# A fused convolution, scan and attention kernel: where the wide weights are awaited, how a bank is opened, who works beside the first B/C set, and the order of the tail

### Which function is being tuned?

```python
# x: (16, 32, 16, 16)
# 1. deformable 3x3 convolution: offsets, bilinear samples, products, batch norm, SiLU
off = conv2d(x, offset_w) + offset_b
sampled = bilinear_gather(x, py + dy, px + dx)            # 9 taps
y = einsum('ncphw,ocp->nohw', sampled, deform_w)
x1 = silu((y - mean) * gamma * rsqrt(var + eps) + beta)
# 2. selective scans: four directions (ss2d) and one sequence (mamba), 8 states each
xc = silu(dwconv(xi))
dtr, B, C = split(proj(xc));  dt = softplus(dt_w @ dtr + dt_b)
h = h * exp(dt * A) + dt * B * x_t;   ys = sum(h * C) + D * x
f_illum = (layernorm(sum of four ys) * silu(z)) @ out_w.T
f_refl  = (ys_mamba * silu(z_mamba)) @ m_out_w.T
x2 = (1 - E0) * f_illum + E0 * f_refl + x1                # E0 = sigmoid(illum_w x1)
# 3. two self-attentions one after the other, 256 positions, per image
out = gamma * softmax(q.T k) v + x
```

### What does the change do?

- TensorE no longer waits for the wide weights (`WIDE`) ahead of the gather loop, but at the matmul that reads them. GpSimd's and ScalarE's own waits stay.
- The bank of the direct taps is opened by tap 7 itself (`start` true on its first products); the matmul that adds `YG` comes after tap 7.
- The x-hats of tap 8 are issued after the hats of tap 7, its y-hats after the gather of tap 6. The small matmuls of `step_weights` go behind the loop, one warming matmul is there instead of two, and ScalarE copies `WDT` behind the two `X1P` halves.
- GpSimd starts `step_inputs(0)` only after `bc_first`; VectorE's `high_part(1)` goes behind `inputs_of(0)`.
- GpSimd no longer adds the two halves of unit 8 (`HCS`); TensorE sums the two states of unit 8 as those of every other unit. The variance matmul stands ahead of `spread_c` of unit 9. The matmul of `G` into the bank `B_F` stands ahead of the wait for `GM`.

The diff, without the declarations:

```diff
...
             pool.wait_ge(xc_ready, 1)
+            pool.wait_ge(bc_first, 1)
             step_inputs(0)
...
             pool.wait_ge(um_ready, 1)
-            pool.wait_ge(hc_ready, SS_UNITS + 1)
-            pool.tensor_tensor(HCS[:, :], HC[:, SS_UNITS % 2, 0, :], HC[:, SS_UNITS % 2, 1, :], ALU.add).then_inc(hcs_ready, 1)
             for a in range(2):
...
             def gather_direct(t):
+                if t == TURNED:
+                    pe.wait_ge(abs_ready, CHUNKS)
                 pe.wait_ge(m_ready, t + 1)
                 for ch in range(NC2):
                     for h in range(SH):
                         for b in range(NB):
                             at = HALF * h + C * b
                             mm = pe.matmul(bank(B_X1)[at:at + C, 0:L], Z[:, b, ch, t * C:(t + 1) * C],
-                                           MB[:, t % M_RING, ch, b * L:(b + 1) * L], start=False,
+                                           MB[:, t % M_RING, ch, b * L:(b + 1) * L],
+                                           start=(t == TURNED and ch == 0),
                                            stop=(t == K2 - 1 and ch == NC2 - 1), skip_group_check=True)
...
             pe.wait_ge(z_ready, 2)
-            pe.wait_ge(ld_wide, 16)
             for t in range(K2):
                 if t < TURNED:
                     gather(t)
                 else:
-                    if t == TURNED:
-                        step_weights()
-                        pe.wait_ge(yg_ready, 1)
-                        pe.wait_ge(abs_ready, CHUNKS)
-                        pe.matmul(bank(B_X1)[:, 0:L], WIDE[:, W_SUMCH, :], YG[:, :], start=True, stop=False,
-                                  skip_group_check=True)
                     gather_direct(t)
-                if t + 3 < K2:
+                if t == TURNED:
+                    pe.wait_ge(ld_wide, 16)
+                    pe.wait_ge(yg_ready, 1)
+                    pe.matmul(bank(B_X1)[:, 0:L], WIDE[:, W_SUMCH, :], YG[:, :], start=False, stop=False, skip_group_check=True)
+                if t + 3 < K2 - 1:
                     hats(t + 3)
-            keep_warm(2)
+                if t + 4 == K2 - 1:
+                    pe.wait_ge(hi_ready, K2)
+                    pe.wait_ge(lo_ready, K2)
+                    x_hats(K2 - 1)
+                if t == TURNED - 1:
+                    y_hats(K2 - 1)
+            step_weights()
+            keep_warm(1)
             pe.wait_ge(cw_ready, 2)
...
                     spread_b(n + 2)
+                if n == SS_UNITS:
+                    pe.wait_ge(sq_ready, 1)
+                    pe.wait_ge(da_ready, SS_UNITS)
+                    pe.matmul(bank(B_VAR)[:, 0:L], SMALLW[:, S_ONES, :], SQ[0:HALF, :], start=True, stop=True)\
+                        .then_inc(var_done, 1)
                 if n + 1 < UNITS:
...
                     low_rank(NG, XM).then_inc(mdt_done, 1)
-                if n == SS_UNITS:
-                    pe.wait_ge(sq_ready, 1)
-                    pe.wait_ge(da_ready, SS_UNITS)
-                    pe.matmul(bank(B_VAR)[:, 0:L], SMALLW[:, S_ONES, :], SQ[0:HALF, :], start=True, stop=True)\
-                        .then_inc(var_done, 1)
-                    pe.wait_ge(hcs_ready, 1)
-                    pe.matmul(bank(B_YM)[:, 0:L], WIDE[:, W_SUMH, :], HCS[:, :], start=False, stop=False)\
-                        .then_inc(ysum_done, 1)
-                else:
-                    if n == COL_UNITS:
-                        pe.wait_ge(dcenter_ready, 1)
-                        pe.wait_ge(yk_ready, 1)
-                        pe.matmul(bank(B_YS)[:, 0:L], DCENTER[:, :], XC[0:HALF, :], start=True, stop=False)
-                        pe.matmul(bank(B_YS)[:, 0:L], WIDE[:, W_ID, :], YK[:, :], start=False, stop=False)
-                    sum_states(n)
+                if n == COL_UNITS:
+                    pe.wait_ge(dcenter_ready, 1)
+                    pe.wait_ge(yk_ready, 1)
+                    pe.matmul(bank(B_YS)[:, 0:L], DCENTER[:, :], XC[0:HALF, :], start=True, stop=False)
+                    pe.matmul(bank(B_YS)[:, 0:L], WIDE[:, W_ID, :], YK[:, :], start=False, stop=False)
+                sum_states(n)
                 if n == 0:
...
             pe.matmul(qk, FW[:, FW_OUT:FW_OUT + P], G[:, :], start=False, stop=False)
+            pe.matmul(bank(B_F)[:, 0:L], SMALLW[:, S_OUTW, :], G[0:HALF, :], start=False, stop=False)
             pe.wait_ge(gm_ready, 1)
             pe.matmul(qk, FW[:, FW_MOUT:FW_MOUT + P], GM[:, :], start=False, stop=True).then_inc(qk_done, 1)
-            pe.matmul(bank(B_F)[:, 0:L], SMALLW[:, S_OUTW, :], G[0:HALF, :], start=False, stop=False)
             pe.matmul(bank(B_F)[:, 0:L], SMALLW[:, S_MOUTW, :], GM[0:HALF, :], start=False, stop=True)\
...
             act.activation(YG[:, :], bank(B_GATHER)[:, 0:L], ACT.Copy).then_inc(yg_ready, 1)
-            act.wait_ge(wdt_done, 1)
-            act.activation(WDT[:, :, :], bank(B_WDT)[0:HALF, 0:3 * P].rearrange("p (i m) -> p i m", i=3), ACT.Copy)\
-                .then_inc(wdt_ready, 1)
             act.wait_ge(pads_zero, 2)
...
                                bias=BNT[rows, :], scale=BNS[rows, :]).then_inc(x1_ready, 1)
+            act.wait_ge(wdt_done, 1)
+            act.activation(WDT[:, :, :], bank(B_WDT)[0:HALF, 0:3 * P].rearrange("p (i m) -> p i m", i=3), ACT.Copy)\
+                .then_inc(wdt_ready, 1)
             act.wait_ge(conv_done, 1)
...
             dve.tensor_tensor(BC[96:P, 0, :], BCR[96:P, 0, :], BC[96:P, 0, :], ALU.subtract).then_inc(bc_first, 1)
-            high_part(1)
             def inputs_of(n):
...
             inputs_of(0)
+            high_part(1)
             rest_part(1)
...
```

More of the change, by code:

```diff
@@ L155, in build @@
         FW = sb("FW", [P, NFW])
-        HCS = sb("HCS", [P, L])
         NBQ = sb("NBQ", [HALF, 2])
@@ L214, in build @@
         (warm_ready, nbq_ready, qk_done, q_ready, k_ready, v_done, v_ready, s_done, min_ready, exp_ready,
-         fold_done, fold_ready, ones_ready, wv_ready, hcs_ready, rc_ready, share_pool, share_dve, turned, pt_act, pt_dve, av_done, xo_ready, out_done) = sems(
+         fold_done, fold_ready, ones_ready, wv_ready, rc_ready, share_pool, share_dve, turned, pt_act, pt_dve, av_done, xo_ready, out_done) = sems(
             "warm_ready nbq_ready qk_done q_ready k_ready v_done v_ready s_done min_ready exp_ready "
-            "fold_done fold_ready ones_ready wv_ready hcs_ready rc_ready share_pool share_dve turned pt_act pt_dve av_done xo_ready out_done")
+            "fold_done fold_ready ones_ready wv_ready rc_ready share_pool share_dve turned pt_act pt_dve av_done xo_ready out_done")
         def window(ky, kx, rows=P):
```

### What does the profiler show before the change?

One profiled execution on the slowest core, in us unless ns is written; L12 is line 12 of the kernel. 1 busy time (PEld: TensorE's weight loads), 2 busy tenths in 40 slices (PEclk: granted clock), 3 DMA queues, 4 the chain that ended last, 5 costly groups with the idle time before them and its releaser, 6 DMA issues.

```text
span 83.2 us, 1306 instructions; the slowest of 8 cores (81.8 to 83.2 us)
## 1 busy us (share of the span) xinstructions
PE 72.5 (87%) x432; PEld 43.5 (52%) x432; DVE 59.1 (71%) x110; ACT 46.4 (56%) x100; POOL 37.6 (45%) x54
## 2 busy tenths in 40 slices
PE   5989987599999999999888999999597998896760
PEld 2235852343546377676655676666253565564420
DVE  4347899055985067999999999994899439638730
ACT  2469799347354226996999867605514048526600
POOL 6000059874996033437139999999106002202300
PEclk9999999759999999999999999999999999999999
DMA  1889999500000000000000000000000000000001
GB/s 35 194 219 273 292 214 233 85 8 0 0 0 4 0 0 0 0 4 0 8 0 0 0 4 0 0 0 0 8 0 0 0 0 0 0 0 0 0 0 32
DMA packets 1942, 3.35 MB, mean 40 GB/s; under 512 B 688, under 2 KB 1488, under 8 KB 1808
## 3 DMA queue, kind: packets, MB, share of 16 engines
q1 hardware_dynamic: 1744, 3.22, 15.5%
q10 hardware_dynamic: 192, 0.06, 0.4%
HBM read 3.21 MB, written 0.07 MB: 39 GB/s over the span
## 4 chain that ended last, share of the span: by engine, by line
PE 33%; POOL 25%; DVE 15%; issue 12%; ACT 5%; DMA 5%; POOLq 1%; DVEq 0%; ACTq 0%
DMA COLS<-in_cols 5%; PE PSUM L508 5%; PE PSUM L480 4%; POOL BC L350 3%; PE PSUM L820 3%; PE PSUM L471 3%; PE PSUM L777 3%; POOL AB L317 2%; PE PSUM L497 2%; DVE MN L1170 2%; POOL DT L410 2%; POOL DTT L406 2%; POOL HCS L417 2%; PE PSUM L578 2%; POOL DTS L401 2%
## 5 line engine op out<-in xcount | busy, mean ns | idle before, releaser
L1064 DVE TENSOR_TENSOR MB<-PSUM,WX 128x1024 f32<-128x1024 f32 x9 | 11.0, 1225 | 4.0 <-PE PSUM L480 3.2
L1120 DVE TENSOR_TENSOR_SCAN HST<-DA,DBX 128x512 f32<-128x512 f32 x10 | 12.2, 1224 | 0.0
L618 PE MATMUL PSUM<-HC,WIDE 128*128 128x256 f32 x36 | 9.4, 382 | 0.0
L307 POOL TENSOR_TENSOR HS<-AB,HS 64x256 f16<-64x256 f32 x7 | 4.6, 671 | 9.5 <-DVE HS L1055 9.3
L854 ACT ACTIVATE WX<-PSUM 128x512 f32<-128x512 f32 x9 | 5.4, 597 | 5.8 <-PE PSUM L471 5.8
L596 PE MATMUL PSUM<-BC,SELBC 128*128 128x256 bf16 x40 | 6.7, 275 | 1.9 <-DVE DBX L1106 0.8
L1106 DVE TENSOR_TENSOR DBX<-PSUM,U 128x512 f32<-128x512 f32 x10 | 6.8, 678 | 1.8 <-POOL U L413 1.4
L422 POOL TENSOR_SCALAR PN<-PB,RC,COLS 128x256 f32<-128x256 f32 x4 | 2.2, 551 | 12.0 <-DVE RC L1176 12.0
L618 PEld LDWEIGHTS PSUM<-HC,WIDE 128*128 128x128 f32 x36 | 6.3, 190 | 1.0 <-issue 0.3
L924 ACT ACTIVATE DA<-PSUM,ANEG 128x255 f32<-128x255 f32 x16 | 6.5, 472 | 0.1
L480 PE MATMUL PSUM<-HS,SELXY 128*128 128x256 f16 x36 | 6.3, 306 | 0.0
(11 more groups left out here) (203 smaller groups left out, 162.5 us busy)
## 6 DMA issues: line engine op xcount, KB each, us to landing
WIDE<-in_wide SPq DMA_DIRECT2D x1, 1216.0 KB, 9.3
SMALLW<-in_small SPq DMA_DIRECT2D x1, 416.0 KB, 10.7
SELBC<-in_selbc SPq DMA_DIRECT2D x1, 256.0 KB, 11.1
FIRST<-in_first SPq DMA_DIRECT2D x1, 252.0 KB, 3.9
SELXY<-in_selxy SPq DMA_DIRECT2D x1, 192.0 KB, 4.8
SELPH<-in_selph SPq DMA_DIRECT2D x1, 192.0 KB, 4.9
ATT<-in_att SPq DMA_DIRECT2D x1, 192.0 KB, 10.9
EARLY<-in_early SPq DMA_DIRECT2D x1, 96.0 KB, 3.9
```

The lines of the kernel that those rows point to most:

```text
L618: mm = pe.matmul(to, WIDE[:, W_SUMC if g < NG else W_SUMH, :], scan_order(HC[:, n % 2, j, :], g), start=(n == 0 and j == 0), stop=last)
L1064: dve.tensor_tensor(MB[:, t % M_RING, :, :], bank(HAT_BANKS[t % 2] + 1, 2).rearrange("p (c n) -> p c n", c=NC2), WX[:, t % 2, :].unsqueeze ...
L1120: dve.tensor_tensor_scan(HST[:, i, :, :].rearrange("p s n -> p (s n)"), DA[:, n % DA_RING, :, :].rearrange("p s n -> p (s n)"), DBX[:, i, ...
```

### How fast was the old version?

| what | value |
|---|---|
| time, median of 3 runs | 84.57 us (84.41 to 84.66) |
| the profiled execution's own time | 84.97 us |
| its span on the slowest core | 83.2 us (81.8 to 83.2 over the cores) |
| busy: TensorE, VectorE, ScalarE, GpSimd | 87%, 71%, 56%, 45% of the span |
| mean granted clock of TensorE | 0.968 to 1.000 over the cores |
| chain that ended last | PE 33%, POOL 25%, DVE 15%, issue 12%, ACT 5%, DMA 5% |

### What was expected?

Where the change acts, the prediction took the kernel to be a chain of handovers between TensorE, VectorE and GpSimd. Its terms, 0.7 + 0.5 + 0.5 = 1.7 us, gave 82.9 us, range 82.2 to 84.0.

### What happened to the run time?

Run time went down by 0.76%.

| | before | after |
|---|---|---|
| time, ratio with 95% interval | 1 | 0.9924 (0.9895 to 0.9954), 0.64 us of 84.52 |
| the profiled execution's own time | 84.97 us | 83.79 us |
| its span on the slowest core | 83.2 us | 82.0 us |
| GpSimd busy, instructions | 37.6 us, 54 | 35.9 us, 53 |
| TensorE busy, matmul instructions | 72.5 us, 432 | 71.7 us, 433 |

The kernel became 0.64 us faster, where 1.7 us were forecast. The ratio leaves out 9 of the 16 runs of the changed kernel, in which one core had its clock lowered for longer (mean 0.959) and which took 85.06 to 85.34 us; over all 16 runs of each the medians are 84.52 us before and 85.07 us after, so the gain holds only where the clock was not lowered for longer.

A forecast was written before the change was run, and what follows sets the result against it.

The forecast's parts named there:

- Gather stage: Around the last MB: tap 7 and YG's sum run beside it, only tap 8 is left behind; net 0.7 us.
- First B/C set: VectorE's path to the first scan: the last subtraction, without GpSimd beside it, falls from 0.90 us towards 0.43; gain 0.5 us.
- moving the next high part only reorders: On VectorE's path to the first scan: placing the next set's high part later was given no gain or cost.
- Tail: Behind the scans: state sums end 0.4 us earlier without HCS, G's other product fills a wait; together 0.5 us.
- fills the wait for GM instead of delaying the scores: In the tail on TensorE: G's product into the other bank, up to 0.70 us, runs while GM is awaited.
- be lost to other waits: Over the whole kernel: parts of the forecast gain may vanish in other waits, the reason given for the range.
- The way to slower: Thinner TensorE work around the last MB lowers the clock; convolution and first spreads take twice as long: 85.9 us; slower 0.06.

### Why the forecast gain came out at less than half

The forecast was 1.7 us, in three terms; 0.64 us were measured (ratio 0.9924, 0.9895 to 0.9954). The main cause: two of the three terms were given back by two reorderings of the same change, because both VectorE's next step and the scores were waiting for TensorE's queue. Undoing both moves took the stretch from the first MB (product of hats) to the last row minimum of the attentions from 63.58 to 62.70 us, against 64.14 before. This is shown in the stages; in the time of the slowest core it is not, as the one run with both moves undone and no core's clock lowered for longer took 83.53 us, beside 83.50 to 84.17 for the changed kernel.

**Gather stage, forecast 0.7 us: the step held, at 0.6 us.** The bank of the direct taps was forecast full 1.0 us sooner, of which 0.3 us would be lost in front of the convolution. From the last MB to X1P the kernel took 1.52 us instead of 2.50, the convolution stage lost 0.22 us, and the MB train 0.1 to 0.2, as the last y-hats came late (the last MB waited 0.29 us for them). Two sizes inside the sum were off and nearly cancel: 0.35 us had been allowed for the y-hats, and tap 8 had been taken to start as soon as the last MB was there, but started 0.30 us later, behind the sum with YG. With this part of the change alone the kernel ran at 0.9843 of before (0.9782 to 0.9904), and 63.53 instead of 64.14 us lay between first MB and last minimum: 0.6 us. It is the whole gain of the change.

**First B/C set, forecast 0.5 us: the size of the faster subtraction was right, the step "moving the next high part only reorders" failed.** Without GpSimd beside it the subtraction took 0.42 us instead of 0.90. But VectorE did not run serially there. Its next operations wait for TensorE's spreads, and before the change it made the high part of the next set in that wait. Moved behind the first DBX, that operation left VectorE idle for 0.26 and 0.52 us and then stood on the path to the scan: XK to first scan took 5.88 us, and 5.85 before. With that one operation put back it took 5.36 us. So holding GpSimd back is worth about 0.5 us by itself, and the move took 0.52: 0.33 us as the operation stood between DBX and the scan, and 0.19 us as DBX itself started later, which no run explains. GpSimd's own chain did move along: the stretch from the first scan to the end of the last kept its 25.61 us in every kernel.

The GpSimd reference of the Trainium skill ("GPSIMD Engine Reference", Specifications) says that GpSimd shares its SBUF interfaces with VectorE, with contention for VectorE instructions that have two SBUF inputs. The trace agrees: the subtraction, with two such inputs, took 0.90 us beside GpSimd and 0.42 alone, while U, which reads PSUM and SBUF, took 0.43 us beside GpSimd too.

**Tail, forecast 0.5 us: the sums came sooner, and the step that G's product into the other bank "fills the wait for GM instead of delaying the scores" failed.** GM started 1.84 us behind the last scan instead of 2.17, 0.33 us where 0.4 were forecast. No wait for GM was left to fill. Before the change GM's q/k product started 0.68 us behind G's, where two alike follow after 0.43 with no wait, so at most 0.25 us were free. With only this move undone the step was 0.55 us, and next to nothing of it was a wait for GM: G's own product had waited for its input, and behind such a product the next one, with its input ready, came after 0.54 us too. The moved product therefore pushed GM's product, on which Q, K and the scores hang, from 0.48 to 1.18 us behind GM's start. Putting it back brought the first row minimum from 5.10 to 4.74 us behind the last scan, against 5.07 before.

That price is the change of rows and not the added product. The order made 128-, 64-, 128- and 64-row products alternate, each starting 0.62 to 0.63 us behind the last, where two of a kind follow after about 0.43. With the same number of products in the same order, but the moved one made of 128 rows, 4.71 us were measured instead of 5.10, that is 0.39 us for two changes of rows fewer. The tiling page of the Trainium skill ("TensorEngine Tiling (Array Packing)", Key Properties) has the rule: "Changing tiling mode (not just tile) drains the TensorE". The trace agrees in so far as each change between 128 and 64 rows cost 0.2 us, with the next weight load idle for 0.33 us ahead of it; whether these products are two modes in the page's sense, no run here shows.

**The range, 82.2 to 84.0 us, and the direction.** 0.9924 of 84.52 us is 83.9 us: faster, as forecast, and just inside the range, but a full microsecond above the likeliest case of 82.9. What failed was adding three terms and allowing for parts only to "be lost to other waits": two of the three were lost whole. The terms that the forecast had right add up to 0.6 + 0.5 + 0.3 = 1.4 us, which is what the kernel with both moves undone shows in its stages (1.44 us by the medians of the cores, 1.37 by the fastest).

**The way to slower, a lower granted clock around the last MB, did not come there:** the convolution showed full clock on every core, X1P to XK 3.55 to 3.56 us. The clock fell elsewhere, in the profiled run from about 75 us on, and it did decide the time: the 9 of 16 runs of the changed kernel with one core at mean clock 0.959 took 85.06 to 85.34 us, more than the 84.52 us of before. Runs of the kernel before with such a core took 85.42 to 85.66 us, but they were fewer (4 of 19).

### What carries over to other kernels?

Before an operation of an in-order engine is moved off "its" chain, look at what the engine waits for next: if that is another engine's result, the operation was filling a wait and costs nothing where it stands; moved, it can land on the path (here an operation of 0.42 us cost 0.52). Before a product is pulled forward into a wait, check that the wait is still there once the other parts of the change have acted, and count what it does to the sequence of matmul shapes. When several edits act at different stages, measure start-to-start intervals of each stage on every core: here all but the train of MBs (0.12 us) repeat within 0.03 us where clocks agree, while the total scatters by more than the whole gain.

### What did the runs show of the hardware?

**Rows of products on TensorE.** In the tail a float32 product of 256 columns starts 0.43 us behind one with the same number of rows. It is 0.54 us where the first of the two came behind a wait or a change of rows, 0.53 where the rows change between the two, and 0.62 to 0.63 where 128 and 64 rows alternate. A product into the other bank followed after 0.54 us, as one into the same bank did in the same place, so the bank adds nothing.

**The granted clock decides which core is last.** In the profiled runs some cores had full clock throughout and others a stretch near the lower level (1.2 GHz), at one or both of two places: around 15 to 19 us, right behind TensorE's 0.89 us wait for the hats of tap 3, or from about 75 to 80 us. Two cores of one run of the kernel with the high part put back (page, granted clock in 40 slices; first core 3, then core 6):

```profile
PEclk9999999659999999999999999999999999999579
```

```profile
PEclk9999999999999999999999999999999999999999
```

The stretch from first to last MB took 15.06 us on core 3 and 13.49 on core 6, and from the last minimum to the output 5.30 against 4.03: 1.6 and 1.3 us. The granted clock of core 3 was 0.76 between 13 and 20 us and 0.72 between 74 and 80 us; on core 6 it was 1.00 in both.

Both cores ran the same program with the same wait ahead of it, so the wait alone does not decide. In the profiled run before, the two cores with the early stretch had no late one; in the kernels with the gather part changed four cores of mean clock 0.959 were profiled, and all four had both; the changed kernel had such a core in 9 of 16 runs. Among the 19 runs of the kernel before that were taken beside the experiments, 4 had such a core, and of the 4 of all but the gather part none; of the 41 of the six kernels with the gather part (the changed one included) 24 had, with the gather part alone 1 of 4. That points at the gather part, but on runs so few and uneven it is not shown, nor is why the clock falls on one core and not on another; both stay open.

**The wait for the wide weights hardly mattered.** On one of the eight cores before it held the first gather up: there the weights landed at 14.98 us and the gather started at 15.06 us, after 2.23 us of idle TensorE, and the MB train took 14.11 us instead of 13.30 to 13.42. That core was not the slowest.
